# Two attention layers with a routed feed-forward: setup order, router and bias per block, table split width, and the path of the ratio

## What was changed

In the first attention the weight setup is made per layer and ahead of the second pair of statistics; GpSimd's memsets stand ahead of step 0; the router and the down bias are done per block inside the steps; the tables are split in 128 x 1024 halves, into buffers of their own, and DMAs carry the parts to their places. In the feed-forward the ratio is split into three bf16 columns beside the low-rank parts, goes through their transposes, and is spread to all partitions by one product with a matrix of ones; the output product runs with the hidden parts outermost.

```diff
 # ScalarE and GpSimd: the split, now in six casts and four subtracts of 128 x 1024
-        UP_CASTS = {2: (0,), 3: (1,), 5: (2,), 8: (3,), 9: (4,), 10: (5,), 11: (6,), 12: (7,)}
-        UP_RESTS = {3: (0,), 5: (1,), 9: (2,), 11: (3,)}
+        UP_CASTS = {2: (0,), 3: (1,), 5: (2,), 6: (3,), 8: (4,), 9: (5,)}
+        UP_RESTS = {3: (0,), 4: (1,), 6: (2,), 7: (3,)}
+        def split_cast(act, n):
+            if n >= 2:
+                act.wait_ge(split_pool, n - 1)
+            if n >= 4:
+                act.wait_ge(up_part_out[n - 4], 32)
+            act.activation(up_part[n % 4], raw_up[:, n % 2 * 1024:(n % 2 + 1) * 1024], ACT.Copy).then_inc(split_act, 1)
 # SyncE
+            for n in range(6):
+                sp.wait_ge(split_act, n + 1)
+                tb, stage = n % 2, n // 2
+                dst = (up_hm[tb][0:64], up_hm[tb][64:128], up_lo[tb][0:64])[stage]
+                for half in range(2):
+                    sp.dma_start(dst[:, half * 1024:(half + 1) * 1024], up_part[n % 4][64 * half:64 * half + 64, :]
+                                 ).then_inc(up_part_out[n % 4], 16)
 # GpSimd: the down bias, inside step j (before: one loop behind the steps); the memsets stand ahead of step 0
+                k = j - 5
+                if L == 0 and here(k):
...
+                    pool.wait_ge(m_ln, k + 1)
+                    xk = x_res[:, k * W:(k + 1) * W].rearrange("p (t d) -> p t d", t=CHUNK)
+                    pool.tensor_tensor(xk, xk, spread(bias_rows[:, :], 1, CHUNK), ALU.add).then_inc(down_bias, 1)
 # VectorE: setup
             stats(0, 0)
-            stats(0, 1)
...
-            for j in ATT_STEPS[0]:
+            attention_step(0, 0)
+            stats(0, 1)
+            for j in ATT_STEPS[0][1:]:
                 attention_step(0, j)
 # TensorE: transposes and products of the weights, per layer
+                    if L == 0 and k == 0:
+                        pe.wait_ge(weights_in, 16)
+                        for layer in range(2):
+                            for i, w in enumerate((wq[layer], wk[layer])):
+                                ins = pe.transpose(banks[:, 6 - 2 * layer, i * 128:(i + 1) * 128], w, ident)
+                            ins.then_inc(wt_pe, 1)
...
+                if L == 0 and j < 2:
+                    pe.wait_ge(w_ready, j + 1)
...
+                    pe.matmul(banks[:, 5, 0:128], k_nat, q_nat, start=True, stop=True)
 # TensorE: the router, one block in each step
+                k = j - 6
+                if L == 0 and here(k):
+                    router_up(k)
...
-                if L == 0 and j == CHUNKS + 1:
-                    router_up(0, 4)
                 if L == 0 and j == CHUNKS + 3:
-                    router_up(4, 6)
-                if L == 0 and j == CHUNKS + 4:
-                    keep_clock(KEEP_TAIL, 3)
-                    router_up(6, 7)
                     keep_clock(KEEP_TAIL, 3)
 # TensorE, feed-forward: output product and ratio
-                    for i in range(CHUNK):
-                        for fc in range(FC):
-                            if i == 0:
-                                pe.wait_ge(ff["h"], FC * k + fc + 1)
+                    for fc in range(FC):
+                        pe.wait_ge(ff["h"], FC * k + fc + 1)
+                        for i in range(CHUNK):
...
+                    pe.matmul(banks[:, 3, :], ratio_rows[0:LP, 0:1].broadcast_to([LP, 128]), lora_T(k)[:, 0:W],
+                              start=True, stop=True).then_inc(ff["ratio_pe"], 1)
...
-                    for i in range(CHUNK):
-                        ins = pe.matmul(banks[:, 3, i * D:(i + 1) * D],
-                                        r_ratio[:, i:i + 1].broadcast_to([128, 128]), ident, start=True, stop=True)
-                    ins.then_inc(ff["ratio_pe"], 1)
 # VectorE, feed-forward: the ratio's three bf16 columns
+                    link(dve.tensor_copy(ratio_part(0), r_ratio))
+                    link(dve.tensor_tensor(r_rest, r_ratio, ratio_part(0), ALU.subtract))
+                    link(dve.tensor_copy(ratio_part(1), r_rest))
...
+                    dve.tensor_tensor(ratio_part(2), r_rest, ratio_part(1), ALU.subtract).then_inc(ff["ratio_w"], 1)
```

More of the change, by code:

```diff
@@ L44 @@
 PROJ = LORA_E + LR
+LP = 6 * LR + 3
 def spread(ap, axis, n):
@@ L163, in flamingo_kernel @@
         oh_b_T = shared[:, 512:1024].bitcast(BF16)
+        up_part = [region_h[:, 10240 + i * 512:10752 + i * 512].bitcast(BF16) for i in range(4)]
         up_hm = [region_t[:, 0:1024].bitcast(BF16), region_t[:, 1024:2048].bitcast(BF16)]
@@ L225, in flamingo_kernel @@
                                                    sem("bias_ready"))
-        w_ready, wg_pe, wg_ready = sem("w_ready"), sem("wg_pe"), sem("wg_ready")
+        wt_pe, w_ready, wg_pe, wg_ready = sem("wt_pe"), sem("w_ready"), sem("wg_pe"), sem("wg_ready")
         tables_up = sem("tables_up")
+        up_part_out = [sem(f"up_part_out_{i}") for i in range(4)]
         m_stats, m_ln, m_lnT_pe, m_lnT, m_xt = (sem("m_stats"), sem("m_ln"), sem("m_lnT_pe"),
@@ L266, in flamingo_kernel, with split_rest @@
         B_UNITS = lambda T: (() if T // 4 > 3 else (3,)) if T % 4 == 0 else () if T // 4 > 2 else ((0,), (1,), (2,))[T % 4 - 1]
[L268 to L289, removed]
+        SPLIT = 6
+        def split_cast(act, n):
[4 more added lines that the diff above has]
+            act.activation(up_part[n % 4], raw_up[:, n % 2 * 1024:(n % 2 + 1) * 1024], ACT.Copy).then_inc(split_act, 1)
+        def split_rest(pool, n):
+            src = raw_up[:, n % 2 * 1024:(n % 2 + 1) * 1024]
+            pool.wait_ge(split_act, n + 1)
+            pool.tensor_tensor(src, src, up_part[n], ALU.subtract).then_inc(split_pool, 1)
         def x_block(b, g, x):
@@ L359, in _ @@
                         for half in range(2):
-                            sp.dma_start(raw_up[64 * half:64 * half + 64, tb * 2048:tb * 2048 + 2048],
-                                         table).then_inc(up_raw_in, 16)
+                            sp.dma_start(raw_up[64 * half:64 * half + 64, tb * 1024:(tb + 1) * 1024],
+                                         table[:, half * 1024:(half + 1) * 1024]).then_inc(up_raw_in, 16)
                 if k == 3:
@@ L455, in attention_step @@
                 for n in UP_RESTS.get(j, ()) if L == 0 else ():
-                    split_rest(pool, n, raw_up, up_hm, up_lo)
+                    split_rest(pool, n)
                     pool.wait_ge(split_pool, n + 1)
+                k = j - 5
+                if L == 0 and here(k):
+                    if k == 0:
+                        pool.wait_ge(router_in, 16 * 4)
+                        link(pool.tensor_scalar(bias_rows[:, :], bias_rows[:, :], tgate[:, 2:3], None, ALU.mult))
+                    pool.wait_ge(m_ln, k + 1)
+                    xk = x_res[:, k * W:(k + 1) * W].rearrange("p (t d) -> p t d", t=CHUNK)
+                    pool.tensor_tensor(xk, xk, spread(bias_rows[:, :], 1, CHUNK), ALU.add).then_inc(down_bias, 1)
+                    pool.wait_ge(down_bias, k + 1)
             link(pool.memset(power[:, :], -0.5))
+            for tb in range(2):
+                link(pool.memset(up_lo[tb][64:128, :], 0.0))
+            pool.memset(region_r[:, 0:2048], 0.0).then_inc(tables_up, 1)
+            pool.wait_ge(tables_up, 1)
             for j in ATT_STEPS[0]:
                 attention_step(0, j)
[L463 to L475, removed]
             pool.wait_ge(m_xt, CHUNKS)
@@ L597, in attention_step @@
                         act.wait_ge(up_raw_in, 64)
-                    split_cast(act, n, raw_up, up_hm, up_lo)
+                    split_cast(act, n)
             for j in ATT_STEPS[0]:
                 attention_step(0, j)
[L603 to L610, removed]
             def x_blocks_out(b):
@@ L616, in x_blocks_out @@
                 ins.then_inc(xbd_ready, 1)
+            act.wait_ge(ru["log_pe"], CHUNKS)
+            copy(logT_up.rearrange("p (q t n) -> p t q n", q=4, n=4),
+                 banks[:, 5, 256:512].rearrange("p (t q n) -> p t q n", q=4, n=4)).then_inc(ru["log"], 1)
             act.wait_ge(m_xt, CHUNKS)
@@ L621, in _ @@
             x_blocks_out(0)
+            act.wait_ge(ru["gap"], 1)
+            act.activation(egap[:, :], gap[:, :], ACT.Exp).then_inc(ru["egap"], 1)
             x_blocks_out(1)
+            act.wait_ge(ru["oh_pe"], 1)
+            copy(oh_up_T[:, 0:512].rearrange("p (s P x) -> p s x P", s=2, x=2),
+                 banks[:, 4, :].rearrange("p (s x P) -> p s x P", s=2, x=2)).then_inc(ru["ohT_a"], 1)
             for u in range(0, 32, 2):
@@ L686, in _ @@
                     attention_step(1, ATT1_EARLY[T])
+            rest = l_rest.rearrange("p (m c) -> p m c", c=LR)
+            parts = l_parts.rearrange("p (m c) -> p m c", c=LP)[:, :, 0:6 * LR].rearrange(
+                "p m (six c) -> p m six c", six=6)
             def ff_front(j):
@@ L717, in ff_back, with middle_parts @@
                     copy(parts[:, :, 4, :], low)
```

(118 more changed lines are left out.)

25 lines of the change are left out of this document (12 added, 13 removed).

## What the kernel has to compute

```python
x = x + tanh(g_xattn[0]) * L0_xattn(layernorm(x), ctx, ctx, ...)   # causal attention, one head, output product Wff
x = x + tanh(g_ffn[0])   * L0_ffn(layernorm(x), ...)               # kmoe up (32x32 -> 64x64), gelu, kmoe down
x = x + tanh(g_xattn[1]) * L1_xattn(layernorm(x), ctx, ctx, ...)   # attention
x = x + tanh(g_ffn[1])   * L1_ffn(layernorm(x), ...)               # base MLP with low-rank experts, top 2 of 4
# kmoe: logits = x @ W_router.T ; top 2 of 64 ; Y = A[idx] x B[idx]^T ; out = sum_k prob_k Y_k * scale + bias
# L1_ffn: h_e = relu(x Wi^T + low_e B_e) ; out = sum_e w_e (h_e Wo^T)
```

## The kernel as it stood

| | us |
|---|---|
| median of 3 runs | 493.0 (491.74 to 497.93) |
| profiled execution | 497.62 |
| its span in the trace | 495.8 |
| busy: TensorE | 393.7 (79%) |
| busy: VectorE | 298.4 (60%) |
| busy: ScalarE | 276.2 (56%) |
| busy: GpSimd | 168.8 (34%) |

### One profiled run, no edit

One profiled execution on the slowest core, in us unless ns is written; L12 is line 12 of the kernel. 1 busy time (PEld: TensorE's weight loads), 2 busy tenths in 40 slices (PEclk: granted clock), 3 DMA queues, 4 the chain that ended last, 5 costly groups with the idle time before them and its releaser, 6 DMA issues. The chain is left out here.

```text
span 495.8 us, 18891 instructions
## 1 busy us (share of the span) xinstructions
PE 393.7 (79%) x8226; PEld 307.8 (62%) x8226; DVE 298.4 (60%) x871; ACT 276.2 (56%) x500; POOL 168.8 (34%) x241
## 2 busy tenths in 40 slices
PE   1587676786997877797876868667997699999995
PEld 1465354376997777655765767656755376777664
DVE  1657657326676776672545446535896767767732
ACT  2259766545658777594333424255885646565430
POOL 2616612695003443121001111332445154344442
PEclk9999887776999999989899999989999779999998
DMA  7950000000002233102000000004100000001000
GB/s 205 232 148 23 1 1 2 1 1 3 5 11 63 76 97 86 31 3 86 3 5 3 6 4 5 4 3 118 33 2 1 2 0 22 22 24 43 23 22 21
DMA packets 21651, 17.83 MB, mean 36 GB/s; under 512 B 1888, under 2 KB 18656, under 8 KB 21312
## 3 DMA queue, kind: packets, MB, share of 16 engines
q1 hardware_dynamic: 21568, 16.62, 12.5%
HBM read 14.51 MB, written 2.10 MB: 34 GB/s over the span
## 5 line engine op out<-in xcount | busy, mean ns | idle before, releaser
L531 ACT ACTIVATE region_a<-banks 128x1024 f32<-128x1024 f32 (+3 forms) x49 | 38.8, 815 | 35.7 <-PE banks L1395 18.3
L505 POOL TENSOR_TENSOR region_a<-region_h 128x512 f32<-128x512 f32 x32 | 39.9, 1268 | 49.5 <-DVE region_h L1087 49.3
L514 POOL TENSOR_TENSOR x_res<-x_res,w_att 128x128 f32<-128x128 f32 x32 | 14.0, 459 | 96.5 <-DVE w_att L1005 96.5
L485 POOL COPY region_r<-region_x 32x256 f32<-32x256 f32 x64 | 25.5, 398 | 60.8 <-PE banks L1315 57.9
L997 DVE COPY region_t<-banks 64x1024 f32<-64x1024 f32 x16 | 19.6, 1228 | 43.5 <-PE banks L1447 42.2
L531 ACT ACTIVATE region_h<-banks 128x512 f32<-128x512 f32 (+2 forms) x40 | 29.6, 775 | 24.2 <-PE banks L1129 10.0
L531 ACT ACTIVATE region_t<-banks 64x1024 f32<-64x1024 f32 x16 | 16.3, 1017 | 46.6 <-PE banks L1447 43.6
L1395 PE MATMUL banks<-shared,region_r 128*64 128x128 bf16 x1024 | 33.7, 220 | 7.9 <-DVE region_a L984 4.9
L1315 PE MATMUL banks<-region_h,region_r 64*64 64x64 f32 x1024 | 37.5, 217 | 1.6 <-issue 1.6
L1333 PE MATMUL banks<-region_r,region_a 64*64 64x64 f32 x1024 | 29.0, 225 | 11.0 <-issue 10.7
L1395 PEld LDWEIGHTS banks<-shared,region_r 128*64 128x64 bf16 x1024 | 29.5, 110 | 11.2 <-DVE region_a L984 5.8
(11 more groups left out here) (204 smaller groups left out, 975.8 us busy)
## 6 DMA issues: line engine op xcount, KB each, us to landing
x_res<-in_x SPq DMA_DIRECT2D x8, 256.0 KB, 8.2
region_h<-in_ctx SPq DMA_DIRECT2D x8, 256.0 KB, 4.3
region_a<-in_w_down_router SPq DMA_DIRECT2D x16, 128.0 KB, 3.0
region_t<-in_ctx SPq DMA_DIRECT2D x8, 256.0 KB, 3.8
out_x<-x_res SPq DMA_DIRECT2D x8, 256.0 KB, 2.3
region_h<-in_b_up SPq DMA_DIRECT2D x2, 512.0 KB, 9.0
region_h<-in_a_up SPq DMA_DIRECT2D x2, 512.0 KB, 11.6
region_t<-in_a_down SPq DMA_DIRECT2D x8, 128.0 KB, 2.8
```

The costliest lines, as they stand in the source:

```text
L485: pool.tensor_copy(dst, src).then_inc(xbd_pool, 1)
L505: pool.tensor_tensor(h_s(k)[:, part], h1_s[:, part], h2_s[:, part], ALU.add).then_inc(ff["h"], 1)
L531: return act.activation(dst, src, ACT.Copy)
```

## Timing with the edit

Change in run time: -6.1%.

The changed kernel takes 463.46 us (median of 4, 462.59 to 469.93) where the kernel before takes 493.85 us (median of 4): ratio 0.9386, 95% interval 0.931 to 0.9462. In a later series of runs it is 467.18 us against 492.62 us, 0.9491 (0.9426 to 0.9556). The profiled execution of the first series (469.93 us, span 468.1 us) fell into a slower state, 1.6% above the fastest run, so a second trace from the later series (467.27 us, span 465.5 us) serves where stages are compared.

The account below looks back on a forecast made before the run. The kernel was taken as a row of stages with their own limits, TensorE bounding feed-forward. Gains 8 + 10 + 4 + 6 + 3.5 = 31.5 us, taken as 28, gave 465 us, range 456 to 476.

Parts of the forecast that it names:

- the start: First attention: statistics behind the per-layer weight setup and memsets in the initial wait bring block 0's z about 8 us earlier.
- the steps: Attention steps: fewer, narrower split casts and router products block by block in TensorE's idle time gain an estimated 10 us.
- the feed-forward loop: Feed-forward steps, bound by TensorE: one bf16 ratio product saves an estimated 0.8 us in about seven steps, 6 us.
- the end: Last output product, 4.81 us after all four hidden parts: with parts outermost only the last quarter remains, gaining 3.5 us.
- the forecast's worry: Later steps may wait for inputs instead, so 28 us was taken from the sum of 31.5 us.
- two compares of VectorE: One-hot compares after the last step, 3.30 us beside GpSimd's bias adds, would run alone; part of a 4 us gain.
- 4 behind them: Behind the last step: the second-last router block and its filler leave the path and the compares run alone, 4 us.
- The row of 4.78 us: Router products of four blocks at once, said to hold TensorE for 4.78 us inside an attention step.
- The forecast's way to a slower kernel: Bias adds inside steps slow VectorE and twelve small split-part transfers hold the gather: about 506 us; slower given 0.02.

## Review

### Why the prediction came out, and where its sum was wrong

The forecast of 465 us (456 to 476) met 463.46 us, and 467.18 us in a later series. The total is right; of its terms, the start was right, the steps far too large, the feed-forward loop too small, and the end came out at its number for half of its reason. In part the total is luck: the stages that the forecast named gave 22.3 us in the traces instead of the 31.5 us of its sum, and another 8.0 us of the 30.3 came from stages that no edit touches (in the later series the medians differ by 25.4 us only).

The main cause of the gain, shown by undoing parts, is an earlier start of attention (7.9 us) and a feed-forward loop whose TensorE work got shorter and no longer waits for the last hidden part (9.9 us, and 3.5 us behind it). With the weight setup alone put back the kernel took 477.9 us, with the output product's order alone put back 477.3 us, with the ratio's old path alone 473.1 us, in a series in which the kernel before took 495.9 us.

Start: "z about 8 us earlier". The first product of attention, z, went from 27.36 to 19.18 us, 19.5 in a second trace, and back to 28.2 us with the old setup; later stages moved with it, so the forecast's worry that they would wait for inputs was idle. The forecast named the statistics and the memsets only as things moved. The trace gives the memsets a price. VectorE's setup operations in the kernel before, beside two memsets of 3.69 us together on GpSimd, then the same three in the changed kernel, where the memsets are over by then:

```profile
18.36 1.61 DVE L825 TENSOR_SCALAR w_att<-w_att,tgate 128x128 f32<-128x128 f32 x1
18.55 1.48 DVE L826 TENSOR_SCALAR bias_x<-bias_x,tgate 128x128 f32<-128x128 f32 x1
19.95 1.90 DVE L828 TENSOR_SCALAR bias_x<-row_c,tgate 128x128 f32<-128x128 f32 x1
```

```profile
14.91 0.28 DVE L855 TENSOR_SCALAR w_att<-w_att,tgate 128x128 f32<-128x128 f32 x1
15.11 0.28 DVE L856 TENSOR_SCALAR bias_x<-bias_x,tgate 128x128 f32<-128x128 f32 x1
15.30 0.28 DVE L858 TENSOR_SCALAR bias_x<-row_c,tgate 128x128 f32<-128x128 f32 x1
```

From the first of them to the end of the last it is 3.5 us before and 0.7 us after. In the same way two compares of VectorE at the end of the routing (one-hot masks of the chosen experts) fell from 3.30 us beside GpSimd's bias adds to 1.29 us, as forecast. The Trainium skill, "SBUF — State Buffer", section "Who interferes with whom", says that VectorE and GpSimd share one pair of ports, that one of them waits out the other's whole instruction when VectorE runs in a two-port mode, which `tensor_scalar` can enter, and that a VectorE instruction with two SBUF inputs contends with a GpSimd instruction that reads SBUF. Both traces agree with that: the 1.48 to 1.90 us are `tensor_scalar` operations, the 3.30 us compares with two SBUF inputs beside adds that read SBUF.

Steps and routing: the router's products, four blocks at once before, were to be made block by block and so "fit its idle time" (TensorE's), for 10 us in the steps and 4 behind them. This is the step that failed. Together they gave 1.0 us, 91.0 to 90.0 from the first z to the first gather product. Behind the last router group the way to the gather did shrink, from 12.5 us (105.87 to 118.38) to 9.8 us (99.69 to 109.48), 2.7 of the 4. But from the first z to that group it grew, from 78.5 to 80.2 us, although ScalarE's casts fell from eight of 1.9 us to six of 1.04. TensorE was idle in these steps for some 19 of the 90 us, yet not at that place: in the trace its products keep the order of the program, and the block of 2.08 us stands between the o products and z (in the last steps, which have no z, ahead of the transposes), on the chain that paces the step. It pushes z back by 2.0 us, and z then takes 2.08 instead of 1.22 us at a granted clock of 0.50. With only the block moved behind z and the transposes the stretch took 77.6 instead of 90.0 us and the kernel 459.7 us: 13.4 us less than before, near the 14 that the forecast counted on, and the place of the block had eaten it. How much of the 12.4 us is the block's own time in the chain, and how much the clock that fell behind it, is not parted. With the router put back into its groups of blocks, all else as changed, the stretch took 85.6 us; so by these single traces some 5 us of the 13.4 come without the block form and 8 with it. Idle time of an engine had been read as idle time anywhere.

The price of the groups was misread as well. The row of 4.78 us that the forecast took holds ten of the sixteen records; the whole group of four blocks is this, in the kernel before:

```profile
84.65 7.60 PE L1140 MATMUL banks<-region_h,shared 128*64 128x256 f32 x16
```

So all eight blocks cost 15.7 us in groups (7.60 + 3.96 + 2.08 + 2.08) and 16.6 us one by one: the split changed the place and hardly the work. A block takes as long at either clock level: 2.06 us at a granted 0.50, 2.00 us at 1.00. The moving columns of these products lie eight fp32 apart. In the group of four blocks a column takes 1.85 ns (7.58 us by 16 by 256, at a granted 0.93 in the kernel with the groups put back), in that of two blocks 1.90 ns at a granted 0.50 (3.89 us by 16 by 128, kernel before), where the z products, whose columns lie side by side, take 1.0 ns a column (1.02 us for two records of 512) at the full clock. In the single blocks the weight loads are busy for 1.8 to 1.9 of the 2.0 us, so their time is not the columns' alone for certain. The Trainium skill, "Advanced Engine Details and Errata", section "SBUF Cachelines", says that a read which goes to another 16-byte line at each access pays a penalty; the trace agrees, though a kernel with the columns laid side by side was not tried.

Whether the block form, at the place that the change gives it, is a gain is not shown: with the router put back into groups the stretch was 4.4 us shorter, but the kernel was slower, 472.7 against 467.2 us, and the trace puts the loss into kmoe down, a later stage that is not edited.

Feed-forward: the forecast gave 6 us for the ratio's shorter product and 3.5 us at the end, where the output product no longer follows all hidden parts at its full length of 4.81 us. The end shrank from 13.0 to 9.5 us, the 3.5 us forecast, but the order gives 1.9 of them: with the output product's old order put back the end took 11.4 us, and there the 26 records behind the last part took 3.17 us at a granted clock of 1.00, where they had taken 4.79 us at 0.64 in the kernel before. The other 1.6 us is that clock, which the forecast had read as the length of the work; what raised it is not shown. The loop gave 9.9 us instead of 6, and only in part for the reason given. A full step is 11.49 us before and 10.74 us after; with the old ratio products but the new order it is 11.34 us, with the new ratio product but the old order 11.70 us. So in a full step the ratio saves 0.60 us, and not the 0.8 of the forecast, only where the order has taken the wait away; alone it saves nothing there, since TensorE then waits 0.74 us for GpSimd's last hidden part. The forecast priced the order at the end only. More than half of the loop's gain, 5.1 us, lies in its first step: 17.4 us before (391.07 to 408.47, 2.74 us of it waiting for ScalarE's first h1, and a granted clock of 0.76 behind that wait) and 12.3 us after. With the output product's old order put back it was 13.4 us, with the old ratio path 13.9 us, so neither edit alone accounts for it.

What nobody forecast: kmoe down, with no edit in it, went from 104.3 to 97.1 us. Over eight traces of seven kernels it took 97.1 to 105.5 us, and not in step with its granted clock (104.3 us at 0.98, 97.1 at 0.96). The two longest, 104.3 and 105.5 us, belong to the two kernels with the router in groups, the six others, 97.1 to 101.4 us, to the block form; four runs of the changed kernel lay within 1.1 us of each other, so this need not be chance between executions. TensorE's idle time there that the profile puts down to no engine is 13.6 us in the kernel before and 7.2 us in the changed one, but 10.1 us in the kernel with the old setup, which took 98.2 us, so it is no full account. The cause stays open. With 104.3 us there the changed kernel's second trace would span 472.7 us; a surplus here and in the loop paid for the 13 us missing from the steps.

The forecast's way to a slower kernel, bias adds that slow VectorE and transfers that hold the gather, did not come: the bias adds stand in the steps at 1.27 us each, and the last four of the twelve transfers were issued from 78.69 to 86.94 us, long before the gather at 108.35 us.

### What to carry to other kernels

Work moved into "idle time" must be placed in the engine's order where the idle time is: put it behind the product that the next stage waits for, not just into the same step. Shortening one piece of a bound engine may only bring it earlier to a wait, so look for the next wait it will meet, and edit both. Look at the granted clock of a row before its length is taken as a price: the last 26 records of the output product took 4.79 us at 0.64 and 3.17 us at 1.00. A total that comes out right is no proof of its terms: cut both traces at common products and compare stage by stage.

### What the runs showed of the hardware

- Three fp32 tensor-scalar operations of VectorE, SBUF to SBUF, of 0.28 us each took 1.48 to 1.90 us beside a GpSimd memset.
- Products whose moving fp32 columns lie eight apart took 1.90 ns a column at a granted clock of 0.50 and 1.85 ns at 0.93, against 1.0 ns at the full clock where columns lie side by side; that the spacing is the cause was not tried.
- The same code (kmoe down) took 97.1 to 105.5 us over eight traces of seven kernels, with equal busy times of VectorE (50.9 us).
